# FP4 codes rounded by a large addition on ScalarE into 32-bit integers, VectorE's code shifts removed, weights' codes kept in place, instruction orders changed

**Profiler page.** The page is one execution under the profiler, slowest core; times in us unless marked ns, Lnnn a source line. Parts: engine busy times, 40 slices in busy tenths (PEclk is TensorE's granted clock), DMA queues, the critical chain, the costliest instruction groups (busy, mean ns, idle before and its releaser), DMA issues.

```text
span 111.7 us, 1906 instructions; the slowest of 8 cores (111.3 to 111.7 us)
## 1 busy us (share of the span) xinstructions
PE 103.3 (92%) x552; PEld 80.3 (72%) x552; DVE 90.1 (81%) x278; ACT 66.0 (59%) x159; POOL 61.4 (55%) x101
## 2 busy tenths in 40 slices
PE   6997799999999599999999999997799999999990
PEld 2346587655768387788988977873467887899990
DVE  0348999956997799996999995889699999998641
ACT  4025948499597559684554289727468374684410
POOL 4060037509890343357369899876622459998600
PEclk9999999999999999999999999999999999999999
DMA  1899991000000000000000000000000000000112
GB/s 49 254 245 277 304 319 46 0 0 0 9 0 0 3 0 0 0 0 6 0 0 3 0 0 0 6 3 0 0 0 0 0 0 0 9 0 3 47 47 94
DMA packets 2458, 4.81 MB, mean 43 GB/s; under 512 B 400, under 2 KB 912, under 8 KB 2448
## 3 DMA queue, kind: packets, MB, share of 16 engines
q1 hardware_dynamic: 2448, 4.70, 13.6%
HBM read 4.17 MB, written 0.52 MB: 42 GB/s over the span
## 4 chain that ended last, share of the span: by engine, by line
PE 67%; ACT 11%; DVE 9%; POOL 4%; DMA 4%; issue 3%; DVEq 0%; POOLq 0%
PE gu_ps L1481 27%; PE dn_ps L1519 9%; PE dn_ps L1421 5%; PE h_ps L1499 4%; PE side_ps L1519 4%; DMA X<-in_x_dram 4%; PE side_ps L1358 3%; PE side_ps L1401 3%; ACT L497 2%; ACT sT L535 1%; ACT wk L582 1%; PE h_ps L1411 1%; POOL xq L368 1%; PE gu_ps L1433 1%; ACT lnT L527 1%
## 5 line engine op out<-in xcount | busy, mean ns | idle before, releaser
L1481 PE MATMUL gu_ps<-wgu_hi,xT_hi 128*128 128x512 f32 (+1 forms) x48 | 15.5, 403 | 0.5 <-DVE xT_lo L974 0.5
L341 POOL TENSOR_TENSOR wst<-wk,wscale 128x1024 f32<-128x1024 bf16 (+2 forms) x5 | 9.1, 1811 | 12.5 <-DVE wk L839 12.5
L353 POOL TENSOR_TENSOR h<-h,hinv 128x512 f32<-128x512 f32 (+1 forms) x16 | 12.3, 789 | 4.7 <-DVE hinv L1016 4.7
L379 POOL TENSOR_TENSOR hq<-hk,hs 128x512 f32<-128x512 bf16 (+1 forms) x16 | 12.6, 798 | 3.3 <-DVE hk L839 3.3
L1481 PE MATMUL gu_ps<-wgu_hi,xT_lo 128*128 128x512 f32 (+1 forms) x48 | 14.1, 376 | 0.0
L1481 PE MATMUL gu_ps<-wgu_lo,xT_hi 128*128 128x512 f32 (+1 forms) x48 | 14.1, 375 | 0.0
L610 ACT ACTIVATE silu<-gu_ps 128x256 f32<-128x256 f32 (+1 forms) x24 | 8.7, 365 | 6.8 <-PE gu_ps L1481 6.7
L368 POOL TENSOR_TENSOR xq<-xk,xs 128x256 f32<-128x256 bf16 x8 | 5.0, 622 | 11.7 <-DVE xk L839 11.7
L1519 PE MATMUL dn_ps<-wd_hi,hT_hi 128*128 128x256 f32 x36 | 10.6, 295 | 0.2 <-DVE hT_lo L981 0.2
L626 ACT ACTIVATE hT_hi<-h_ps 128x512 fp32r<-128x512 f32 (+1 forms) x16 | 7.5, 486 | 4.9 <-PE h_ps L1499 4.9
L1481 PEld LDWEIGHTS gu_ps<-wgu_hi,xT_lo 128*128 128x128 f32 x48 | 8.9, 188 | 1.5
(11 more groups left out here) (161 smaller groups left out, 269.7 us busy)
## 6 DMA issues: line engine op xcount, KB each, us to landing
wst<-in_w_gate_up_dram SPq DMA_DIRECT2D x2, 512.0 KB, 7.3
wst<-in_w_down_dram SPq DMA_DIRECT2D x2, 352.0 KB, 10.0
X<-in_x_dram SPq DMA_DIRECT2D x2, 256.0 KB, 4.0
out_dram<-X SPq DMA_DIRECT2D x4, 128.0 KB, 1.8
params<-in_small_dram SPq DMA_DIRECT2D x1, 400.0 KB, 10.7
wst<-in_w_gate_up_dram SPq DMA_DIRECT2D x1, 384.0 KB, 9.2
wdlT<-in_w_delta_t_dram SPq DMA_DIRECT2D x1, 272.0 KB, 10.4
wspT<-in_w_spin_t_dram SPq DMA_DIRECT2D x1, 256.0 KB, 4.6
```

The costliest lines, as they stand in the source:

```text
L341: last = nc.gpsimd.tensor_tensor(blocks(wst[k][:, 0:n]), blocks(wk[k][:, 0:n].bitcast(BF16)), per_block(wscale[:, k, 0:nb], nb), ALU.mult)
L353: nc.gpsimd.tensor_tensor(blocks(h[:, s, at]), blocks(h[:, s, at]), per_block(hinv[:, s, b0:b1], b1 - b0), ALU.mult).then_inc(f_y_done, 1)
L379: last = nc.gpsimd.tensor_tensor(blocks(hq[:, s, at]), blocks(hk[:, s, at].bitcast(BF16)), per_block(hs1[:, s, b0:b1], b1 - b0), ALU.mult)
L1481: last = nc.tensor.matmul(gu_ps[:, to], left[:, n % DEPTH, c], right[:, c, to], start=(k == 0 and c == 0), stop=(k == 2 and c == C - 1))
```

**Starting point.**

- time, median of 3 runs: 113.79 us (113.75 to 113.87)
- the profiled execution's own time: 113.47 us
- its span on the slowest core: 111.7 us (cores 111.3 to 111.7)
- granted TensorE clock, all cores: 1.0 of full speed
- TensorE (PE) busy: 103.3 us, 92%
- VectorE (DVE) busy: 90.1 us, 81%
- ScalarE (ACT) busy: 66.0 us, 59%
- GpSimd (POOL) busy: 61.4 us, 55%

**Reference program.**

```python
def fp4_quant_dequant(x):            # grid 0, .5, 1, 1.5, 2, 3, 4, 6
    scale = max(|block of 16|) / 6.0
    xn = block / scale
    idx = searchsorted(_MID, |xn|)
    return _GRID[idx] * sign(xn) * scale

def ffn(x, w_gate, w_up, w_down):    # widths 256 -> 704 -> 256
    h = silu(fp4_linear(x, w_gate)) * fp4_linear(x, w_up)
    return fp4_linear(h, w_down)     # fp4_linear quantises both operands

x = x + attention(layernorm(x))      # tanh(beta * (s + global + softmax(sJ s') s))
x = x + ffn(layernorm(x))
x = x + state_space(layernorm(x))    # softplus step, scan over 512 tokens, 16 states
x = x + ffn(layernorm(x))
```

**Change tried.** ScalarE now adds 1.5 * 2**29 to the 16-bit value and writes a 32-bit integer. The f32 addition rounds to a multiple of 64, so the low 16 bits of the result are the shifted code already, and VectorE's 29 shifts are gone. GpSimd reads the low halves, as bf16 with a stride of two. The tiles xk and hk become 32-bit, and the weights' codes overwrite wst, so wk is gone; for w_down the extra copy of the last 64 columns now goes ahead of the in-place product, with a semaphore between them. The lists of all engines but SyncE are reordered. On ScalarE the first table load moves to the head of the list and the second to before a_stok(0). The diff, cut; x_code, x_q, f_code and f_q change as w_code and w_q do, and the lists are reordered elsewhere in the same manner by a place or two:

```diff
--- before.py
+++ after.py
@@ -30,8 +31,8 @@
 UP_Q = 2.0 ** 80
 
 
-TO_CODE = (1.0 + 2.0 ** -16) / 64.0
-CODE_SHIFT = 6
+TO_CODE = 1.0 + 2.0 ** -16
+ROUND_64 = 1.5 * 2.0 ** 29
 
 
 TIE_DOWN = 1.0 + 1.5 * 2.0 ** -22
...
@@ -101,6 +102,7 @@
         ident = sb("ident", [P, P])
         warm = sb("warm", [P, 1])
         eps_c, mhalf_c = sb("eps_c", [P, 2]), sb("mhalf_c", [P, 2])
+        round_c = sb("round_c", [P, 1])
 
 
         params = sb("params", list(small.shape))
...
@@ -140,13 +141,13 @@
 
 
         xn, xq = sb("xn", [P, DEPTH, D]), sb("xq", [P, DEPTH, D])
-        xk = sb("xk", [P, DEPTH, D], U16)
+        xk = sb("xk", [P, DEPTH, D], I32)
         xmax, xs1, xinv = (sb(n, [P, DEPTH, XB]) for n in ("xmax", "xs1", "xinv"))
         xT_hi, xT_lo = sb("xT_hi", [P, DEPTH, C, P], F32R), sb("xT_lo", [P, DEPTH, C, P], F32R)
 
 
...
@@ -217,6 +218,9 @@
 
         def upper(ap):
             return ap.bitcast(U16).rearrange("p (n h) -> p n h", h=2)[:, :, 1]
+
+        def code_of(ap):
+            return ap.bitcast(BF16).rearrange("p (n h) -> p n h", h=2)[:, :, 0]
 
         def w_size(k):
 
@@ -329,21 +333,21 @@
 
             def twice(quantised, code, scale):
                 b0, b1 = FULL * P // BLK, FF // BLK
-                return nc.gpsimd.tensor_tensor(blocks(quantised[:, FF:FC * P]), blocks(code[:, FULL * P:FF].bitcast(BF16)),
+                return nc.gpsimd.tensor_tensor(blocks(quantised[:, FF:FC * P]), blocks(code_of(code[:, FULL * P:FF])),
                                                per_block(scale[:, b0:b1], b1 - b0), ALU.mult)
 
             def w_q(k):
 
                 n = w_size(k)
                 nb = n // BLK
-                pool.wait_ge(w_shift_done, k + 1)
+                pool.wait_ge(w_code_done, k + 1)
                 pool.wait_ge(w_scale_done, k + 1)
-                last = nc.gpsimd.tensor_tensor(blocks(wst[k][:, 0:n]), blocks(wk[k][:, 0:n].bitcast(BF16)),
-                                               per_block(wscale[:, k, 0:nb], nb), ALU.mult)
                 if k >= N_GU:
 
-                    last = twice(wst[k], wk[k], wscale[:, k])
-                last.then_inc(w_q_done, 1)
+                    twice(wst[k], wst[k], wscale[:, k]).then_inc(w_twice_done, 1)
+                    pool.wait_ge(w_twice_done, k - N_GU + 1)
+                nc.gpsimd.tensor_tensor(blocks(wst[k][:, 0:n]), blocks(code_of(wst[k][:, 0:n])),
+                                        per_block(wscale[:, k, 0:nb], nb), ALU.mult).then_inc(w_q_done, 1)
 
             def f_y(i):
                 n, part = divmod(i, 2)
...
@@ -361,22 +365,22 @@
 
             def x_q(n):
                 s = n % DEPTH
-                pool.wait_ge(x_shift_done, n + 1)
+                pool.wait_ge(x_code_done, n + 1)
                 pool.wait_ge(x_s1_done, n + 1)
                 if n >= DEPTH:
                     pool.wait_ge(x_T_ready, n - DEPTH + 1)
-                nc.gpsimd.tensor_tensor(blocks(xq[:, s]), blocks(xk[:, s].bitcast(BF16)), per_block(xs1[:, s], XB),
+                nc.gpsimd.tensor_tensor(blocks(xq[:, s]), blocks(code_of(xk[:, s])), per_block(xs1[:, s], XB),
...
@@ -411,9 +416,9 @@
             w_q(2)
             a_sg()
             w_q(3)
-            w_q(4)
             x_veps(0)
             x_rstd(0)
+            w_q(4)
             x_q(0)
             x_veps(1)
             x_rstd(1)
...
-            s_skip(0)
             s_skip(1)
+            s_skip_add(0)
+            s_skip_add(1)
             s_veps(2)
             s_rstd(2)
-            s_skip_add(0)
-            s_skip_add(1)
             s_skip(2)
             s_skip_add(2)
             x_veps(4)
             x_rstd(4)
             s_veps(3)
             s_rstd(3)
+            x_q(4)
+            x_veps(5)
+            x_rstd(5)
             s_skip(3)
             s_skip_add(3)
-            x_veps(5)
-            x_q(4)
-            x_rstd(5)
             x_veps(6)
             x_rstd(6)
             x_q(5)
...
@@ -579,7 +584,10 @@
             def w_code(k):
                 n = w_size(k)
                 act.wait_ge(w_y_done, k + 1)
-                nc.scalar.activation(wk[k][:, 0:n], upper(wst[k][:, 0:n]), ACT.Copy, scale=TO_CODE).then_inc(w_code_done, 1)
+                if k == 0:
+                    act.wait_ge(const_set, 3)
+                nc.scalar.activation(wst[k][:, 0:n].bitcast(I32), upper(wst[k][:, 0:n]), ACT.Identity, bias=round_c[:],
+                                     scale=TO_CODE).then_inc(w_code_done, 1)
 
             def w_copy(i):
                 whole, high, _ = w_at(i)
...
@@ -663,82 +673,82 @@
                 nc.scalar.activation(dA[:, t], S[0][0:NS, P:2 * P], ACT.Exp, scale=1.0 / D).then_inc(s_dA_done, 1)
 
 
+            load_exp_ln()
             a_norm(0)
             a_lnT(0)
             a_norm(2)
             a_lnT(1)
-            load_exp_ln()
             a_sT(0)
             a_sT(1)
             w_code(0)
             a_eT(0)
+            load_exp_tanh()
+            s_expA()
             a_stok(0)
+            a_stok(1)
+            a_eT(1)
             w_code(1)
-            a_eT(1)
+            w_copy(0)
+            w_copy(1)
+            a_gi()
             a_exp(0)
-            w_copy(0)
-            a_gi()
             w_code(2)
             w_code(3)
-            w_copy(1)
-            a_stok(1)
-            s_expA()
             a_probT(0)
-            a_exp(1)
             w_copy(2)
             w_code(4)
+            w_copy(3)
+            a_exp(1)
+            a_exp(2)
             a_tanh(0)
-            w_copy(3)
-            a_exp(2)
             a_probT(1)
             w_copy(4)
             w_copy(5)
             a_exp(3)
             x_norm(0)
             a_probT(2)
-            load_exp_tanh()
+            a_probT(3)
+            a_tanh(1)
+            x_code(0)
             w_copy(6)
-            x_code(0)
-            a_tanh(1)
-            a_probT(3)
-            w_copy(7)
             a_tanh(2)
             x_T(0)
             x_norm(1)
+            w_copy(7)
             a_tanh(3)
             x_norm(2)
             x_code(1)
             f_silu(0)
             x_T(1)
             f_silu(1)
+            f_silu(2)
+            w_copy(8)
             x_code(2)
+            f_silu(3)
             x_norm(3)
-            f_silu(2)
             x_T(2)
-            w_copy(8)
-            f_silu(3)
             f_silu(4)
+            f_silu(5)
             x_code(3)
+            f_silu(6)
             f_code(0)
+            f_code(1)
+            f_silu(7)
             x_T(3)
...
@@ -834,9 +844,6 @@
                 n = T + t
                 dve.wait_ge(x_code_done, n - DEPTH + 1)
                 normalise(normX, n, t, xn[:, n % DEPTH])
-
-            def shift(ap):
-                return nc.vector.tensor_scalar(ap, ap, CODE_SHIFT, None, ALU.logical_shift_left)
 
@@ -878,10 +885,6 @@
                 nc.vector.scalar_tensor_tensor(at, at, DOWN_V, per_block(winv[:, k, 0:nb], nb), ALU.mult,
                                                ALU.mult).then_inc(w_y_done, 1)
 
-            def w_shift(k):
-                dve.wait_ge(w_code_done, k + 1)
-                shift(wk[k][:, 0:w_size(k)]).then_inc(w_shift_done, 1)
-
...
@@ -1082,135 +1076,120 @@
             w_max(0)
             w_s1(0)
             w_inv(0)
+            w_max(1)
             w_y(0)
-            w_max(1)
             w_max(2)
+            w_max(3)
+            w_max(4)
             w_s1(1)
             w_s1(2)
+            w_s1(3)
             w_inv(1)
-            w_shift(0)
+            w_inv(2)
             w_y(1)
-            w_max(3)
-            w_max(4)
-            w_s1(3)
-            w_shift(1)
+            w_y(2)
             w_s1(4)
-            w_inv(2)
             w_inv(3)
+            a_nmax(0)
+            w_lo(0)
             w_inv(4)
-            a_nmax(0)
-            w_y(2)
+            w_lo(1)
             w_y(3)
             w_y(4)
-            w_shift(2)
-            w_lo(0)
             a_nmax(1)
-            w_lo(1)
+            a_nmax(2)
             a_rinv(0)
             w_lo(2)
-            w_shift(3)
-            w_shift(4)
             a_rinv(1)
             a_mix(0)
-            a_nmax(2)
+            a_rinv(2)
+            w_lo(3)
             a_add(0)
-            w_lo(3)
             x_stats(0)
             x_aggr(0)
-            a_rinv(2)
             a_nmax(3)
+            x_bias(0)
             w_lo(4)
+            a_rinv(3)
             w_lo(5)
-            x_bias(0)
+            x_max(0)
             a_mix(1)
-            x_max(0)
             x_s1(0)
...
@@ -1229,113 +1206,101 @@
             s_scan(0)
             f_lo(6)
             s_norm(2)
+            s_add(0)
             f_lo(7)
+            x_stats(4)
             s_part(1)
-            s_add(0)
-            x_stats(4)
             x_aggr(4)
             s_steps(1)
             f_add(3)
+            x2_norm(0)
             s_stats(3)
-            x2_norm(0)
+            x_max(4)
             s_aggr(3)
```

(199 more changed lines are left out.)

36 lines of the change are left out of this document (13 added, 23 removed).

**Forecast.** The prediction took TensorE to set the pace in the FFN stages, with gains only before the first FFN matmul and between the FFNs: 0.6 + 1.1 + 0.7 = 2.4 us off 113.8, so 111.4 us, range 109.9 to 113.0.

**Effect.** Change in run time: -2.3%.

The changed kernel took 111.15 us (median, 110.93 to 111.42) against 113.83 us for the kernel before in the same runs: a ratio of 0.9765 (0.9738 to 0.9792), 2.7 us less. The forecast was 111.4 us.

What follows compares the result with a forecast made beforehand.

Steps and rivals of the forecast that it cites:

- the table loads: Two ScalarE loads, at 11.26 us and 21.18 us, removed or moved by the diff; credited with 0.6 + 1.1 us.
- What bounds the FFN stages: In the FFNs TensorE sets the pace, VectorE at 81% busy is not the limit; 29 removed shifts buy little by themselves.
- The first load: Table load of 1.22 us at 11.26 us, only TensorE behind it; it goes, and half, 0.6 us, is credited.
- the second load: Table load of 1.28 us at 21.18 us, ahead of the first exp; moved under TensorE work at 14.81, credited 1.1 us.
- Shifts on the path: Shifts on the chain at 37.88 us and 78.43 us; their removal, with the scan part's reordering, credited 0.7 us.
- the scan part's reordering: New order of steps in the scan part; credited 0.7 us together with the shifts on the path.
- The row that it read between the two FFNs: Shift of 0.29 us at 78.43 us, said with its queueing to hold the product behind back from 77.8 to 78.8.
- Durations of codes and products: ScalarE and GpSimd keep the same element counts; durations expected unchanged with 32-bit results and strided reads.
- The way to the other side: 32-bit writes or strided reads cost a fifth more, new lists delay attention: 114.3 us; slower by over 0.2%: chance 0.08.

**Why the prediction came out near.**

The time, 111.15 us, lies 0.25 us from the forecast of 111.4 us and well inside its range, and the direction was right. The sum behind it was not: its largest term, the table loads, is worth about 0.4 us at most, and what replaced it had been called small. That the number came so near is luck. The main cause of the 2.7 us is the removal of VectorE's 29 shifts together with an order of steps fitted to their absence. In the new order the shifts' work alone costs 5.7 us (cores at full clock, 114.35 against 108.65 us); in the old order taking them out makes the kernel 2.7 us slower (114.15 against 111.4 us).

**What bounds the FFN stages: right there, and wrong as a rule for the whole kernel.** The forecast said that TensorE sets the pace in the FFNs, so that the shifts buy little by themselves, and that the gain must come ahead of the first FFN matmul and between the two FFNs. TensorE's chain does run nearly unbroken in the FFNs before and after, and the changed kernel leads by 1.95 us at the first FFN matmul, loses 0.7 us of it in the first FFN and wins 1.5 us up to the second. But "little by themselves" also leaned on VectorE's 81% of busy time, and that is an average over stages. In the chain of waits of the changed kernel VectorE has 20%, nearly all of it in the attention and in the state-space layer.

**Table loads, credited with 0.6 + 1.1 us: wrong.** With the two loads moved and nothing else the kernel took 113.53 us, a ratio of 0.9994 (0.9975 to 1.0014). The first load stood on the chain only because it was the last thing to end there: without it ScalarE idles 1.29 us for TensorE at the same place. Moving the second one brought the first exp forward by 0.53 us, of which 0.2 us were left at the first FFN matmul. With both put back into the changed kernel the first exp came 1.0 us later, close to the 1.1 us credited for the second load, but cores at full clock took only 0.4 us more in all. The step that failed is reading a piece of the chain as its whole length, without asking what ends next behind it.

**Shifts on the path and the scan part's reordering, 0.7 us together: the kind of gain right, its size much too small, and one of its two rows misread.** With 29 shifts of the old sizes back in the changed kernel's VectorE list, on a spare tile and with nobody waiting, the kernel took 118.04 us. On cores at full clock that is 5.7 us of span more. With real shifts, which also put the round trip over VectorE back, it was 8.6 us (117.2). These places were chosen by when the codes are ready, so another choice may cost less. Much of it is not the shifts' own work of 7.6 us in all but waiting for GpSimd: the spare ones took 14.6 us, and one of 704 columns 2.49 us, inside an add of 3.00 us. The forecast had no term for that. The row that it read between the two FFNs, a shift of 0.29 us that holds a product on GpSimd back by 1 us, was not the cause of that wait: on all engines' timeline GpSimd was busy with its own list until 78.79 us, and the shift had ended at 78.72 us. So there the missing shift brings nothing without a change of GpSimd's list; with both the product starts 0.07 us after its code, where it was 0.99 us.

**Why then 2.7 us and not 9.** The old order had been fitted to the shifts. The new arithmetic in the old order took 118.66 us, 4.4% more than the kernel before. Steps of VectorE that used to start outside GpSimd's products, or near their end, now started well inside them: two scale steps of 0.18 us took 1.81 and 1.73 us, each to the end of a product of 1.93 us. With the scale steps moved out of the products the cores at full clock came down from 114.15 to 112.6 us, still 1.2 us above the kernel before, and no core's clock fell in this place any more; so these holds account for a good half of the loss and the rest stays open. Neither half of the change is faster alone; each half alone is slower. The gain of 2.7 us is the difference of two fitted kernels.

**Durations of codes and products: half wrong.** GpSimd's products were forecast unchanged, and are (792 ns against 798 ns in the mean for h). ScalarE's codes were forecast unchanged and are 0.1 us longer, each of them: 585 ns against 491 ns in the mean for h, 1.15 us against 1.05 us at 128x1024. The added length does not grow with the tile. The Trainium skill, "ScalarE: Activation LUTs", section "What ACT_TABLE_LOAD costs", gives about 93 ns for each operand of an activation that is a [128,1] pointer; the new codes have one such operand, the bias, and the old ones had none. This trace agrees with that number; no run here separates it from the 32-bit result.

**The way to the other side: half of it right.** The forecast named slower writes and strided reads together with a worse order, and an end at 114.3 us. The writes and reads are not the danger (0.1 us for a code, nothing for a product). The order is: the same arithmetic in the old order ends at 118.66 us.

What stays open is which waits of the new order carry the 2.7 us. In the traces the codes of the first x tile wait 1.67 us for GpSimd before and 0.08 us after. Cutting this wait to 0.34 us in the kernel before, by an earlier shift alone or with TensorE's list mended for it too, gave 114.4 us and 115.2 us against 113.9 us: VectorE's next add to X then fell into GpSimd's product and took 0.81 us instead of 0.43. So the lead cannot be put down to this one wait, and was not split further.

**What to carry to other kernels.**

A piece on the chain of waits is worth at most its distance to the next thing that ends behind it; look for what the waiting engine would wait for instead, before crediting the length, and see whether it was idle at all: one that is busy with its own list is not held by the step that you remove. Removing work from VectorE in a hand-ordered kernel moves every later step against GpSimd's instructions, so judge it only with a new order, and look afterwards for short VectorE steps whose duration jumps and which end together with a GpSimd instruction. An average busy share of 81% does not say that an engine isn't the one that sets the pace in the stages that matter.

**What the runs showed of the hardware that was not expected.**

- A VectorE step of 0.18 us took up to 1.81 us, and a shift of 0.4 us took 2.49 us, when they started inside an instruction of GpSimd; their ends agree with the end of that instruction within 0.2 us. The changed kernel is not free of it: on its slowest core a scale step took 0.88 us, to 0.05 us behind the end of a product.
- With the new arithmetic in the old order, a standstill of TensorE of about 3 us in the attention was followed by a granted clock of 0.50, the 1.2 GHz level, for some 6 us. That core's span was 2.6 us longer than that of the core that kept its clock (117.3 against 114.7 us); how much of it is the clock and how much the standstill was not separated. In the changed kernel no core lost its clock.
- The cores of the changed kernel lie further apart, 107.9 to 109.1 us against 111.3 to 111.7 us. VectorE now takes the maxima of the second piece of weights ahead of the division of the first piece by its scales, and on the slowest core it waits 0.45 us for that piece to land:

```profile
12.86 1.22 DVE L864 TENSOR_REDUCE wmax<-wst 128x64 f32<-128x1024 f32 x1 [0.45 <-DMA wst<-in_w_gate_up_dram]
```
